# Decoder layer on one core: where GpSimd makes the sums of x and bias for the next batch in the projections of cross attention

### What does this kernel compute?

```python
def _L0_attn_ref(inputs, W_qkv, b_qkv, W_out, b_out):
    ...                                   # attention per head gives sa (B, S, 256)
    return sa @ W_out + b_out

def _L0_xattn_ref(query, key, value, adj, mask, Wq, bq, Wk, bk, Wv, bv, Wo, bo):
    ...
    Q = heads(query, Wq, bq)
    K = heads(key, Wk, bk)
    V = heads(value, Wv, bv)
    ...

x = x + _L0_attn_ref(_layernorm(x, axis=-1), ...)
x = x + _L0_xattn_ref(_layernorm(x, axis=-1), ctx_1024, ctx_1024, ...)
```

### Which lines change?

The sums of x and bias leave the head of `batch` and get a function of their own. GpSimd calls it for batch 0 ahead of everything, and for batch b + 1 within batch b, between the store of `v` and the parts stores of units 2 and 3. The last batch is called without it, outside the loop. The wait for the load of x is now counted with the help of `wait_apart`.

```diff
             def _(pool):
-                def batch(b):
-                    pool.wait_ge(x_in, b * 16 + 16)
+                def add_bias(b):
+                    wait_apart(pool, k, x_in, b * 16 + 16)
                     for t in range(TT):
                         nc.gpsimd.tensor_tensor(x[:, t], x[:, t], k["bout"][:], ALU.add).then_inc(xb_done, 1)
+
+                def batch(b, more=True):
                     wait_apart(pool, k, x1_done, b * TT + TT)
                     pool.dma_start(batch_rows(scratch["x1"], b), x1[:]).then_inc(x1_out, 16)
                     for u in range(2):
                         store_parts(pool, b, u)
                     wait_apart(pool, k, v_done, b * TT + TT)
                     pool.dma_start(batch_rows(scratch["v"], b), vv[:]).then_inc(v_out, 16)
+                    if more:
+                        add_bias(b + 1)
                     for u in range(2, U):
                         store_parts(pool, b, u)
 
+                add_bias(0)
                 pool.wait_ge(mask_in, 32)
                 for t in range(TT):
                     batch(t)
@@
                 pool.wait_ge(bias_done, TT)
-                with pool.Fori(TT, B) as b:
+                with pool.Fori(TT, B - 1) as b:
                     batch(b)
+                batch(B - 1, more=False)
```

### What did one profiled run look like?

The page is one execution under the profiler, slowest core; times in us unless marked ns, Lnnn a source line. Parts: engine busy times, 40 slices in busy tenths (PEclk is TensorE's granted clock), DMA queues, the critical chain, the costliest instruction groups (busy, mean ns, idle before and its releaser), DMA issues. The chain is left out here.

```text
span 2058.9 us, 39928 instructions
## 1 busy us (share of the span) xinstructions
PE 1732.1 (84%) x10124; PEld 1023.3 (50%) x10125; DVE 1357.4 (66%) x3896; ACT 1033.3 (50%) x2062; POOL 541.6 (26%) x700
## 2 busy tenths in 40 slices
PE   5774499999968885999999999968469799999986
PEld 3443144444435553555555655647334355555543
DVE  3554477777724454989899999935344588888845
ACT  0222266666644444999999999924212122222221
POOL 0001211121213432112221132036257222211066
PEclk9987599999988897999999999989679899999999
DMA  4999544554525555343333434258321211111165
GB/s 133 206 209 208 107 97 93 93 102 89 98 45 204 178 188 135 86 101 86 71 94 94 96 75 99 59 161 295 117 66 58 65 54 55 54 56 56 44 219 154
DMA packets 427897, 231.73 MB, mean 113 GB/s; under 512 B 286821, under 2 KB 401901, under 8 KB 427757
## 3 DMA queue, kind: packets, MB, share of 16 engines
q1 hardware_dynamic: 406452, 162.23, 32.7%
q0 software_dynamic: 21376, 68.70, 11.3%
HBM read 150.69 MB, written 79.76 MB: 112 GB/s over the span
## 5 line engine op out<-in xcount | busy, mean ns | idle before, releaser
L683 DVE CUSTOM_DVE_ANT_0 xa_neg<-xa_sc,kx_bias 128x512 f32<-128x512 f32 x512 | 337.3, 687 | 64.2 <-PE xa_sc L638 55.6
L730 ACT ACTIVATE xa_prob<-xa_neg,xa_nmax 128x512 f32<-128x512 f32 x512 | 352.3, 722 | 27.5 <-DVE xa_nmax L683 25.0
L648 PE MATMUL xa_ptp<-k_ident,xa_prob 128*128 128x128 f32 x2048 | 313.7, 275 | 3.1 <-ACT xa_prob L730 1.9
L648 PEld LDWEIGHTS xa_ptp<-k_ident,xa_prob 128*128 128x128 f32 x2048 | 250.8, 142 | 65.2 <-issue 20.6
L991 DVE CUSTOM_DVE_ANT_0 sa_neg<-sa_sc,kf_causal 128x128 f32<-128x128 f32 (+3 forms) x512 | 232.5, 488 | 69.9 <-PE sa_sc L925 62.7
L1025 ACT ACTIVATE sa_pT<-sa_st 128x512 f32<-128x512 f32 (+3 forms) x512 | 204.6, 439 | 133.0 <-PE sa_st L953 92.7
L2022 PE MATMUL ex_hp<-xk_w,ex_xgT 128*128 x576 | 261.1, 596 | 0.0
L638 PE MATMUL xa_sc<-xa_ks,xa_qs 96*128 96x512 bf16 x512 | 198.2, 388 | 29.0 <-DMA xa_ks<-scratch_parts 28.9
L716 ACT COPY xa_pT<-xa_ptp 128x512 f32<-128x512 f32 x320 | 183.4, 574 | 0.0
L925 PE MATMUL sa_sc<-sa_ks,sa_qs 96*128 96x128 bf16 (+3 forms) x512 | 154.4, 314 | 19.3 <-DMA sa_ks<-scratch_parts 17.8
L2022 PEld LDWEIGHTS ex_hp<-xk_w,ex_xgT 128*128 128x128 f32 x576 | 104.7, 192 | 104.6 <-issue 104.6
(11 more groups left out here) (242 smaller groups left out, 2933.6 us busy)
## 6 DMA issues: line engine op xcount, KB each, us to landing
scratch_qkv<-ps_qkv SPq DMA_DIRECT2D x32, 384.0 KB, 3.5
scratch_parts<-ps_parts POOLq DMA_DIRECT2D x32, 384.0 KB, 3.4
scratch_parts<-pc_parts POOLq DMA_DIRECT2D x32, 384.0 KB, 2.7
scratch_ys<-ex_ysb SPq DMA_DIRECT2D x72, 128.0 KB, 1.7
ps_src<-scratch_qkv SPq DMA_DIRECT2D x128, 64.0 KB, 3.3
kx_mask<-in_mask_Bx1xSxS_ik_dram SPq DMA_DIRECT2D x8, 1024.0 KB
rt_raw<-in_L_ffn_w_dram SPq DMA_DIRECT2D x16, 512.0 KB
sa_qs<-scratch_parts SPq DMA_DIRECT2D x32, 192.0 KB, 2.9
```

The source lines that it names most:

```text
L648: last = nc.tensor.transpose(ptp[:, i % NPT, kt * P:(kt + 1) * P], prob[:, i % NP_, kt * P:(kt + 1) * P], k["ident"][:])
L683: nc.vector.tensor_tensor_reduce(out=neg[:, j % NA], in0=sc[:, bank_of(j)], in1=bias[:, t], scale=-1.0, scalar=HUGE, op0=ALU.add, op1=ALU. ...
L730: nc.scalar.activation(prob[:, j % NP_], neg[:, j % NA], ACT.Exp, bias=nmax[:, j % NM:j % NM + 1], scale=-1.0).then_inc(prob_done, 1)
```

### How fast was the old version?

| | before |
|---|---|
| time, median of 3 runs (lowest to highest) | 2055.98 us (2055.64 to 2056.87) |
| the profiled execution: time, span | 2060.46 us, 2058.9 us |
| busy over the span: PE, DVE, ACT, POOL | 84%, 66%, 50%, 26% |
| sum of x and bias (L1101), one tile, median | 727 ns, x32 |
| add of `at` and x (L1240), one tile, median | 424 ns, x32 |
| first and last sum of x and bias start at | 624.8 and 784.2 us |
| last store of parts starts at | 801.36 us |
| first instructions of the next stage | about 809.4 us |

### What was predicted before the run?

A batch was taken as one loop through all engines, leaving that of TensorE and ScalarE after the change. 28.2 us from six batches and about 0.8 from batch 7 made 2055.98 - 29 = 2027; predicted 2027.5 us, 2021 to 2034.

### Faster or slower?

| | before | after |
|---|---|---|
| time, median (lowest to highest), 4 runs each | 2056.43 us (2055.64 to 2058.43) | 2026.72 us (2021.98 to 2030.44) |
| the profiled execution: time, span | 2060.46, 2058.9 us | 2030.44, 2028.6 us |
| K of batch 0 starts at | 626.94 us | 629.40 us |
| GpSimd begins the next stage at (L597) | 809.43 us | 780.31 us |
| stretch from the one to the other | 182.49 us | 150.91 us |

The account below looks back on a forecast made before the run.

Parts of the forecast that it names:

- The wait is on the loop's path, and goes whole: VectorE's wait before its first add, 5.29 us in some batches and 2.15 us in the others, holds up the loop and disappears whole.
- A batch then takes 18.1 us, as long as batch 0, which had no such wait: Six batches up to batch 7 take 108.6 us at 18.1 each, instead of 136.77 at 22.8: 28.2 less.
- Part of the gain is the clock: TensorE's clock, 0.86 in slow batches, is 1.00 nearly everywhere; 1.8 us allowed for each batch that still drops.
- Batch 7 gains 0.8 us more in its own norm: In the last batch, the norm gives about 0.8 us on top of the 28.2 us of the six batches.
- The sum: Whole kernel: 2055.98 - 29 = 2027 us, with the barrier and later stages unchanged.
- GpSimd has nothing to do there, so the sums are free: Between its v store and next parts store GpSimd idled over 5 us; the four sums take 2.8 us.
- The way to the other side: x lands late, GpSimd holds back the last two parts stores: 2 us in each of seven batches, 2070 us; slower: chance 0.01.

### Why was the prediction right, and where a size was off?

**The main cause.** In the kernel before, VectorE's adds in every batch after the first waited for GpSimd's sums of x and bias, which stood in program order behind two stores and, in four batches, behind a quarter of the mask bias: 33.1 us of waiting in batches 1 to 7. In the changed kernel none of it is left, and the stretch from K of batch 0 to the next stage fell from 182.49 to 150.91 us. Of these 31.6 us, 11.4 come back when only TensorE is kept busy with idle work, so that its clock stays up (171.13 us), and the other 20.2 when the wait goes too. With the sums ahead of the mask bias but still behind the stores the stretch was 167.55 us: 14.9 of the 31.6.

**The wait is on the loop's path, and goes whole.** It did go whole, but not all of it had been on the path. The forecast took this from the gaps of 5.29 and 2.15 us and from GpSimd's idle time ahead of the last stores. That idle time was put at over 5 us; it was 4.2 to 6.3 us in batches 0 to 6, in each of them more than the 2.8 us that the sums need. With the clock held up by idle work, a wait of 5.3 us made a batch 22.16 us long and one of 2.15 made it 19.08, against 17.86 and 17.92 with no sums at all; about 1 us of either wait was hidden. What hides it is time that ScalarE has to spare: in the changed kernel it stands 1.48 us ahead of its copy of the turned xn, because TensorE turns xn only after V. In the kernel before that time was used up, and the late norm reached TensorE by way of ScalarE, whose square root, splits and copy all came late: in batch 6 TensorE turned xn on time, and its third unit still began 10.24 us after K instead of 9.08.

**A batch then takes 18.1 us, as long as batch 0, which had no such wait.** Right: 17.98 us on average over batches 1 to 6, 28.9 us saved where 28.2 was forecast. Subtracting the gaps ahead of the first adds of these batches would have given 25.8 us; it would have missed the clock and the hidden part, and both stand in the length of batch 0.

**Part of the gain is the clock.** Right, and now sized. In the slow batches before, TensorE idled at least 3.08 us for xn and then again for the copy of its turn, and was granted 0.86 on average over the batch, its third unit taking 3.78 us instead of 1.98; that is the step from 2.4 to 1.2 GHz and back. In the changed kernel the idle time ahead of that unit is 1.16 us and the batch is at 1.00. This is in line with the Trainium skill ("TensorE: Matmul & The Clock Gate", What's actually happening): the default state is the throttled one, and activity releases it.

**Batch 7 gains 0.8 us more in its own norm.** This term was mis-sized, as it left out the clock of that batch. From its K to the next stage the last batch took 27.80 us before and 25.12 after, 2.7 less. Its third and fourth unit together fell from 5.40 to 3.70 us:

```profile
791.74 5.40 PE L1138 MATMUL pc_qk<-pc_xnT,km_xw 128*128 128x512 f32 x8 [1.81 <-ACT pc_xnT L1186]
```

```profile
764.44 3.70 PE L1144 MATMUL pc_qk<-pc_xnT,km_xw 128*128 128x512 f32 x8 [1.22 <-ACT pc_xnT L1192]
```

With the idle work alone the batch took 26.12 us, its two units again 3.70, so 1.7 us are the clock; the norm gave the other 1.0.

**The sum.** Forecast 29, measured 29.7 by the medians. That the two are so near rests partly on chance: the stretch itself gave 31.6 us, 2.6 more than the forecast, and the rest of the kernel gave back some of it. K of batch 0 came 2.46 us later in the profile after than in that of before, and at 624.46, 626.21 and 626.15 us in the profiles of three further kernels (sums behind the stores, no sums, idle work for TensorE), so the start of the stage moves by up to 5 us from one execution to another. It is not the new order of GpSimd's work that moves it: the earliest of these starts belongs to the kernel with the sums behind the stores, which begins the stage with the same instructions as the changed one. In the profile after, TensorE stood 3.35 us ahead of turning the context, until its load landed, against 1.26 us before; why the load landed later stays open.

**GpSimd has nothing to do there, so the sums are free.** Nearly right, but a cost was overlooked: the sums now run beside VectorE's subtraction, and hold it up. It stays off the path but for 0.8 us, which is what the stretch gains when the sums are left out altogether (150.10 against 150.91 us).

**The way to the other side** (x lands too late, and GpSimd holds back its last stores) did not occur: x took 3.4 to 7.7 us to land (median 4.2), and was always there when the sums came up; GpSimd waited for it only ahead of batch 0.

### What carries over to other kernels?

An in-order engine that is mostly idle can still set the period of a loop, when the first thing that a batch needs from it stands behind the last thing of the batch before; look for one wait that recurs in each round, and move the early need ahead of the late one. If the first round lacks that wait, its length is a good forecast for the rest: here 17.92 us, against 17.98 that the later ones then took. And a wait that makes TensorE idle can cost a second time, through the clock: here 11.4 us on top of 20.2.

### What did the runs show of the hardware?

GpSimd's sums and VectorE's subtraction of two SBUF tiles hinder each other, in two different ways. The view by line, in the changed kernel, first between 694 and 699.5 us, then between 729 and 736 us (ns min/median/max). The longer one of each pair meets the start of the sums; the 965 ns are beside the last of them:

```profile
L1232 DVE TENSOR_TENSOR pc_rest<-pc_full,pc_parts x2: 965/1007/1049, 695.5 to 698.1; 128x512 f32<-128x512 f32 x2
```

```profile
L1232 DVE TENSOR_TENSOR pc_rest<-pc_full,pc_parts x2: 677/1978/3280, 731.5 to 734.7; 128x512 f32<-128x512 f32 x2
```

The same operation took 0.69 us with no GpSimd sum beside it. In batches 0 to 3, where the sums had begun 0.25 to 0.27 us ahead of it, it took about 1.05 us, and GpSimd's second sum (in batch 3) took 1212 ns instead of 730: the two took turns. In batches 4 to 6, where they began 0.05 to 0.07 us ahead, it took 3.27 to 3.28 us, until all four sums (2.77 us) were through, and in batch 5 no sum was longer than 737 ns. The Trainium skill ("SBUF — State Buffer", SBUF: two separate sides) states that the port pair the two share is an exclusive lock, held for the whole instruction by whoever starts first. Batches 0 to 3 agree with that, each engine standing for one instruction of the other. In batches 4 to 6 the shut-out lasted over four instructions, which is more than the whole of one; why, no run here shows.
